# Column attention: the output product in 64x64 tiles and two banks, moved beside scores and value product

**Profiler page.** The page is one execution under the profiler, slowest core; times in us unless marked ns, Lnnn a source line. Parts: engine busy times, 40 slices in busy tenths (PEclk is TensorE's granted clock), DMA queues, the critical chain, the costliest instruction groups (busy, mean ns, idle before and its releaser), DMA issues.

```text
span 201.3 us, 8199 instructions
## 1 busy us (share of the span) xinstructions
PE 183.0 (91%) x3277; PEld 135.1 (67%) x3278; DVE 146.5 (73%) x353; ACT 100.8 (50%) x188; POOL 69.5 (35%) x106
## 2 busy tenths in 40 slices
PE   7779868999999899998999998999989999999872
PEld 2556446687777777676877777776868778776651
DVE  3467567779779779597697797696896987776841
ACT  0212346648366565556474574655574655745210
POOL 8412366712804614425228037145253250000000
PEclk9995799999999999999999999999999999999995
DMA  5910000000100100100100001001001000010011
GB/s 142 237 10 3 2 0 3 0 3 3 30 2 3 29 5 0 26 0 0 26 0 16 14 0 26 0 0 26 0 0 26 0 11 18 0 29 3 3 26 26
DMA packets 3777, 3.78 MB, mean 19 GB/s; under 512 B 1440, under 2 KB 3232, under 8 KB 3760
## 3 DMA queue, kind: packets, MB, share of 16 engines
q1 hardware_dynamic: 3088, 2.69, 5.8%
q10 hardware_dynamic: 640, 0.81, 1.7%
q0 software_dynamic: 32, 0.03, 0.1%
HBM read 1.96 MB, written 1.57 MB: 18 GB/s over the span
## 4 chain that ended last, share of the span: by engine, by line
PE 79%; ACT 7%; issue 5%; DVE 4%; POOL 3%; ACTq 0%; POOLq 0%; DVEq 0%
PE scores L712 14%; PE mix L731 12%; PE back_and_out L748 9%; PE proj L669 9%; PE back_and_out L758 9%; PE turned_scores L770 8%; PE proj L689 6%; PE proj L681 5%; ACT z_sb L368 5%; PE proj L660 3%; DVE gn_stats L417 2%; POOL group_avg L270 2%; PE mix L589 1%; ACT probsT L392 1%; PE scores L638 1%
## 5 line engine op out<-in xcount | busy, mean ns | idle before, releaser
L471 DVE TENSOR_REDUCE row_max<-scores 128x8 f32<-128x512 f32 x48 | 33.2, 692 | 28.8 <-PE scores L712 28.8
L731 PEld LDWEIGHTS mix<-v_sb,probsT 64*64 64x64 f32 x1536 | 29.8, 134 | 12.1 <-issue 9.3
L712 PE MATMUL scores<-z_sb,xt 64*64 64x256 f32 x384 | 31.8, 401 | 6.0 <-ACT z_sb L368 5.1
L478 DVE TENSOR_TENSOR shifts<-scores,row_max 128x512 f32<-128x512 f32 x48 | 33.2, 692 | 2.0
L731 PE MATMUL mix<-v_sb,probsT 64*64 64x33 f32 x1536 | 31.0, 219 | 2.1 <-ACT probsT L392 2.1
L392 ACT ACTIVATE probsT<-turned_scores 128x512 f32<-128x512 f32 x48 | 28.6, 597 | 7.9 <-PE turned_scores L770 6.9
L368 ACT ACTIVATE z_sb<-proj 128x512 f32<-128x512 f32 x45 | 24.4, 596 | 16.0 <-PE proj L669 16.0
L669 PE MATMUL proj<-xsplit,wz 128*128 128x512 f32 x90 | 28.3, 429 | 1.2 <-DVE xsplit L454 1.2
L770 PE MATMUL turned_scores<-ident,shifts 128*128 128x128 f32 x192 | 28.8, 273 | 0.0
L770 PEld LDWEIGHTS turned_scores<-ident,shifts 128*128 128x128 f32 x192 | 23.1, 140 | 3.1
L378 ACT ACTIVATE gate<-proj,half_bg 128x512 f32<-128x512 f32 x24 | 16.5, 686 | 17.4 <-PE proj L689 17.4
(11 more groups left out here) (119 smaller groups left out, 228.1 us busy)
## 6 DMA issues: line engine op xcount, KB each, us to landing
out_y<-x_sb SPq DMA_DIRECT2D x24, 64.0 KB, 2.0
x_sb<-in_x ACTq DMA_DIRECT2D x2, 256.0 KB, 4.6
x_sb<-in_x SPq DMA_DIRECT2D x2, 256.0 KB, 5.7
x_sb<-in_x SPq DMA_DIRECT2D x2, 128.0 KB, 6.4
x_sb<-in_x ACTq DMA_DIRECT2D x2, 128.0 KB, 6.7
wqk_in<-in_L_conv_wq SPq DMA_DIRECT2D x1, 64.0 KB, 6.7
wqk_in<-in_L_conv_wk SPq DMA_DIRECT2D x1, 64.0 KB, 6.8
w_in<-in_L_conv_wv SPq DMA_DIRECT2D x1, 64.0 KB, 6.5
```

Source lines behind the costliest of these rows:

```text
L471: nc.vector.reduce_max(row_max[:, k % 2, :].rearrange("p (h q) -> p h q", h=2), by_head, axis=AXIS.X).then_inc(max_ready, 1)
L478: nc.vector.tensor_tensor(shifts[:, k % 2, :, :, :].rearrange("p q h t -> p h q t"), by_head, row_max[:, k % 2, :].rearrange("p (h q) -> p ...
L712: done = nc.tensor.matmul(scores[r * S:r * S + S, h2, 0:HP * S].rearrange("p (q t) -> p q t", q=HP), xt[rows, b, c:c + S], z_sb[rows, b, : ...
L731: done = nc.tensor.matmul(mix[r * S:r * S + S, h2, q * VW:q * VW + VW], probsT[rows, kn % 2, q, r * S:r * S + S], v_sb[rows, b, r, t, q, : ...
```

**Starting point.**

- median of 3 runs: 203.44 us (203.22 to 203.5)
- the profiled execution's own time: 203.26 us
- its span: 201.3 us
- PE, PE weight loads: 183.0 us (91%), 135.1 us (67%)
- VectorE (DVE): 146.5 us (73%)
- ScalarE (ACT): 100.8 us (50%)
- GpSimd (POOL): 69.5 us (35%)
- mean granted clock of TensorE: 0.971
- chain that ended last: PE 79%, ACT 7%, issue 5%, DVE 4%, POOL 3%

**Computes.**

```python
def _L0_conv_ref(msa_act, msa_mask, ln_g, ln_b, wq, wk, wv, wg, bg, wo, bo):
    x = jnp.swapaxes(msa_act, -2, -3)
    mask = jnp.swapaxes(msa_mask, -1, -2)
    bias = (1000000000.0 * (mask - 1.0))[..., :, None, None, :]
    x = _layernorm(x, ln_g, ln_b)
    gate = jax.nn.sigmoid((x @ wg + bg).reshape(*shp, H, AC))
    q = (x @ wq).reshape(*shp, H, AC) * factor
    k = (x @ wk).reshape(*shp, H, AC)
    v = (x @ wv).reshape(*shp, H, AC)
    aff = jnp.einsum('brshc,brthc->brhst', q, k) + bias
    w = jax.nn.softmax(aff, axis=-1)
    out = jnp.einsum('brhst,brthc->brshc', w, v) * gate
    out = out.reshape(*shp, H * AC) @ wo + bo
    return jnp.swapaxes(out, -2, -3)

# _gn: group norm over 32 groups of channels
x = x + _L0_conv_ref(_gn(x), ...)
```

**Modification.** The output product of a tile is computed in 64x64 tiles, eight products in place of four: rows 0 to 63 of the contraction go to OUT[0], in the bank it had, rows 64 to 127 to OUT[1], in the right half of the second mix bank. It stands right behind scores, ahead of mix. In a group's first step output product and mix stand ahead of scores. VectorE adds both halves to x, one after the other, and does the low part of the split ahead of the row maximum in place of behind it.

```diff
--- before.py
+++ after.py
@@ -137,7 +137,7 @@
             ps("proj", 2), ps("scores", 2), ps("turned_scores", 1), ps("mix", 2), ps("back_and_out", 1))
         bank = [t[:, n, :] for t, banks in ((proj, 2), (scores, 2), (turned_scores, 1), (mix, 2), (back_and_out, 1))
                 for n in range(banks)]
-        PROJ, TURN, BACK, OUT = bank[0:2], bank[4], bank[7][:, 0:2 * P], bank[7][:, 2 * P:4 * P]
+        PROJ, TURN, BACK, OUT = bank[0:2], bank[4], bank[7][:, 0:2 * P], [bank[7][:, 2 * P:4 * P], bank[6][:, 2 * P:4 * P]]
 
 
         x_here = [sem(f"x_here{c}") for c in range(len(LOADS))]
@@ -167,7 +167,7 @@
         mixed, recip_ready, att_ready, att_turned, gated_ready, projected = (
             sem("mixed"), sem("recip_ready"), sem("att_ready"), sem("att_turned"), sem("gated_ready"),
             sem("projected"))
-        v_set, y_ready, stored = sem("v_set"), sem("y_ready"), sem("stored")
+        v_set, y_half, y_ready, stored = sem("v_set"), sem("y_half"), sem("y_ready"), sem("stored")
 
         block = ctx.enter_context(nc.Block())
 
@@ -458,20 +458,22 @@
                 dve.wait_ge(projected, TPG * (n + 1))
                 dve.wait_ge(norm_step, NORM_STEPS * (n + 1))
                 y = x_sb[:, bass.ds(n * TPG, TPG), :].rearrange("p t c -> p (t c)")
-                nc.vector.tensor_tensor(y, OUT[:, 0:TPG * C], y, op=ALU.add).then_inc(y_ready, 1)
+                nc.vector.tensor_tensor(y, OUT[1], y, op=ALU.add).then_inc(y_half, 1)
+                dve.wait_ge(y_half, n + 1)
+                nc.vector.tensor_tensor(y, OUT[0], y, op=ALU.add).then_inc(y_ready, 1)
 
             def iteration(it, first, last):
                 for k in range(TPI + (DRAIN if last else 0)):
                     j, g, i = TPI * it + k, GPI * it + k // TPG, k % TPG
                     if summed(k, first) is not None and k < TPI + DRAIN - 1:
                         add_to_x(GPI * it + summed(k, first))
+                    if i == 2 and k < TPI and not (last and k >= TPI - TPG):
+                        split_lo(it, k // TPG + 1)
                     if k < TPI:
                         dve.wait_ge(scores_done, j + 1)
                         by_head = scores[:, :, 0:HP * S].rearrange("p h (q t) -> p h q t", q=HP)
                         nc.vector.reduce_max(row_max[:, k % 2, :].rearrange("p (h q) -> p h q", h=2), by_head,
                                              axis=AXIS.X).then_inc(max_ready, 1)
-                        if i == 2 and not (last and k >= TPI - TPG):
-                            split_lo(it, k // TPG + 1)
                         dve.wait_ge(max_ready, j + 1)
                         if positive(j - 1):
                             dve.wait_ge(turned, j - 1)
@@ -695,7 +697,8 @@
                     j, g, i = TPI * it + k, GPI * it + k // TPG, k % TPG
                     uses = slot_uses(k, last)
 
-                    if k < TPI:
+                    def score():
+
                         b = (k // TPG) % 2
                         if i == 0:
                             for u in ("z2", "z3"):
@@ -713,6 +716,28 @@
                                     scores[r * S:r * S + S, h2, 0:HP * S].rearrange("p (q t) -> p q t", q=HP),
                                     xt[rows, b, c:c + S], z_sb[rows, b, :, c:c + S], start=True, stop=True)
                         done.then_inc(scores_done, 1)
+
+
+                    if k < TPI and i != 0:
+                        score()
+
+                    for kn in tiles_of(k, LAG_OUT, first, last):
+                        n = TPI * it + kn
+                        t = kn % TPG
+                        pe.wait_ge(gated_ready, n + 1)
+                        if first and n == 0:
+                            pe.wait_ge(wo_here, 16 * 2)
+                        if t == 0 and positive(GPI * it + kn // TPG):
+                            pe.wait_ge(y_ready, GPI * it + kn // TPG)
+                        pe.nop(nofuse=True)
+                        for h2 in range(2):
+                            for part in range(2):
+                                rows = slice(part * S, part * S + S)
+                                for r in range(2):
+                                    done = nc.tensor.matmul(OUT[part][r * S:r * S + S, t * C:t * C + C],
+                                                            gated[rows, kn % 2, h2, r * S:r * S + S],
+                                                            wo_sb[rows, h2, :], start=(h2 == 0), stop=(h2 == 1))
+                        done.then_inc(projected, 1)
 
                     for kn in tiles_of(k, LAG_MIX, first, last):
                         n = TPI * it + kn
@@ -732,22 +757,10 @@
                                                             probsT[rows, kn % 2, q, r * S:r * S + S],
                                                             v_sb[rows, b, r, t, q, :], start=True, stop=True)
                         done.then_inc(mixed, 1)
+                    if k < TPI and i == 0:
+                        score()
                     for u, later in uses[0]:
                         fill(u, it, k // TPG + later)
-
-                    for kn in tiles_of(k, LAG_OUT, first, last):
-                        n = TPI * it + kn
-                        t = kn % TPG
-                        pe.wait_ge(gated_ready, n + 1)
-                        if first and n == 0:
-                            pe.wait_ge(wo_here, 16 * 2)
-                        if t == 0 and positive(GPI * it + kn // TPG):
-                            pe.wait_ge(y_ready, GPI * it + kn // TPG)
-                        for h2 in range(2):
-                            for r in range(2):
-                                done = nc.tensor.matmul(OUT[r * S:r * S + S, t * C:t * C + C], gated[:, kn % 2, h2, r * S:r * S + S],
-                                                        wo_sb[:, h2, :], start=(h2 == 0), stop=(h2 == 1))
-                        done.then_inc(projected, 1)
 
                     for kn in tiles_of(k, LAG_BACK, first, last):
                         n = TPI * it + kn
```

**Outcome.** Run time went up by 2.7%.

The changed kernel took 209.3 us (median of 4 runs, 208.01 to 210.02) against 203.47 us for the kernel before, a ratio of 1.0271 with a 95% interval of 1.0211 to 1.0332. The profiled execution took 210.02 us, its span is 208.1 us.

What follows compares the result with a forecast made beforehand. TensorE, busy 91%, was not everywhere the limit; VectorE's stretch bounded group boundaries. Ten boundaries at 0.28 us slower gave 2.8 us, less 0.6 us for first group and drain: 205.6 us, range 200.8 to 208.2.

Steps and rivals of the forecast that it cites:

- 0.28 us had been forecast: At each of ten group boundaries: the net slowdown, 0.28 us, together 2.8 us.
- VectorE's stretch delays the output product: Group start: nearly gapless VectorE work, lengthened by second addition and early split, starts output product 0.7 us after scores' old start.
- the price of the product in 64x64 tiles beside others of that shape: Output product on TensorE: 16 records cost about 0.22 us instead of 0.38 us, 0.16 us less per step.
- what the first step gives back: A group's first step: 0.16 us saved on the output product, about 0.1 us on scores.
- the 0.1 us: Scores at a group's start: about 0.1 us saved without a change of tile shape.
- the first group and the drain: Both ends of the span: TensorE alone sets the pace there, so 0.6 us comes off the loss.
- the 7.7 us of the tiles: Output product in 48 steps: 0.16 us less each, 7.7 us if all counted; third and fourth steps' savings end in VectorE's stretch.

**Why the direction was right and the size wrong.**

The prediction was a slower kernel at 205.6 us with a range up to 208.2; the kernel took 209.3 us, against 203.47 us for the kernel ahead of the change ("before" in what follows). The loss forecast was 2.2 us, the measured one 5.8 us. A group of four tiles took 14.56 us in place of 13.97 us: 0.59 us more, where 0.28 us had been forecast.

**The main cause.** In a group's first step, output product and value product were put ahead of scores. The output product waits for VectorE's last gated rows and two additions to x, and scores, the row maximum and all that hangs on them wait behind it in TensorE's program order. In the changed kernel scores of a group's first tile began 1.84 us after the last z copy that they need. With scores put back to the front and all else of the change kept, the kernel took 204.08 us, and a group 14.03 us instead of 14.56 us: 0.53 of the 0.59 us that a group had lost.

**How the parts add up, per group.** With the new places and the early split, but the old tiles and one addition, a group took 14.51 us, 0.54 us more than before. Changed to the 64x64 tiles, still with one addition (half of the output product left out of the sum), it took 14.20 us, 0.31 us less. The second addition took 0.36 us (14.20 to 14.56 us). That is +0.59 us. The parts are prices along this path and not independent: the order costs 0.53 us with two additions (14.56 against 14.03 us) and 0.32 us with one (14.20 against 13.88 us). The early split is a small part: with the split put back behind the row maximum a group took 0.14 us less, and the kernel 208.29 us.

**Right: VectorE's stretch delays the output product.** The prediction held that VectorE runs almost without a gap from the third step to the end of the additions, and that the early split and the second addition would push the output product to 0.7 us past the point where scores started. From the start of the third step's scores, scores of the next group came after 7.17 us before (101.83 to 109.00); in the changed kernel the output product came after 7.98 us (104.47 to 112.45). That is 0.81 us. In the group behind it, where VectorE's additions start without a gap, it was 0.36 us (7.29 us before, 7.65 us from 119.19 to 126.84), and so on in turn: 0.59 us on average, somewhat less than forecast.

**Right: the price of the product in 64x64 tiles beside others of that shape.** The estimate was 0.22 us against 0.38 us. In a second step its rows start at 101.97 and the value product at 102.20, 0.23 us later; that step took 2.98 us in place of 3.12 us. The Trainium skill, TensorEngine Tiling (Array Packing), Key Properties, says that a change of tiling mode drains the engine, and the trace of the kernel before agrees: the next product came 0.43 to 0.46 us after the start of the value product where it had the same 64x64 shape, and 0.54 to 0.60 us after it where it had another.

**Wrong: what the first step gives back.** This is the step that failed: 0.16 us for the output product and 0.1 us for scores were counted as savings of the first step. It saved nothing. From its first product to the next tile's scores it took 3.71 us (112.45 to 116.16), against 3.64 us before (109.00 to 112.64), and 3.77 us against 3.59 us in the next group. Two things took the place of the saving. Output product and value product together stood 0.82 us ahead of scores, and 0.89 us in the next group, where their prices beside work of their own shape (0.22 and 0.44 us) give 0.66 us; what makes the difference there, no run isolated. Scores went on for 0.47 us before the next product, 0.49 us before, so the 0.1 us, for which the prediction had no row, was 0.02 us. And the gate products now wait for ScalarE's copy of v, which empties the bank that they write (read from the rows and the program; no run isolated this wait). They stood 0.92 us behind the start of that copy before (111.08 to 112.00), with the output product in between; now nothing is in between, and they start 0.65 us behind it in every group (114.84 to 115.49), once the first copy, 0.6 us long, is over. From v products to gate products that is 1.75 us in place of 2.06 us: taking out 0.38 us of output product gave 0.31 us. The kernel with scores first and one addition shows the same 0.65 us, and its first steps took 3.57 to 3.76 us, against 3.58 to 3.69 us before, so the first step gives nothing back with either order.

So the sum for this group is 0.81 + 0.07 - 0.12 (second step, 3.03 us in place of 3.15 us) = 0.76 us, for the next one 0.36 + 0.18 - 0.16 = 0.38 us, and on average 0.57 us, not 0.28 us.

**Wrong: the first group and the drain.** 0.6 us were to come back there, since TensorE alone would set the pace. From VectorE's first sum of squares to its third, the first groups' stretch (27.80 to 50.24 us, 27.13 to 49.66 us before), only 0.1 us did, and in the drain the span grew by 1.8 us. 0.45 us of it are the last second addition. Most of the rest is clock: from the additions of the last-but-one group to those of the last it took 8.49 us (195.71 to 204.20), at a mean granted clock of 0.69, against 7.18 us before, at 0.90. The kernel with scores put first has the same order in the drain, since no scores are left there, and the same 1.44 us wait for the additions, but its clock stood at 1.00 to the last product, and the same stretch took 7.29 us (190.89 to 198.18). So 1.2 us of the profiled execution went to the half clock. Where the clock falls is not the same in all executions; the four executions of the change had a mean clock of 0.953 to 0.975 and took 208.01 to 210.02 us.

**Where the 7.7 us of the tiles went.** That was 0.16 us in each of 48 steps. In a second step 0.12 to 0.16 us of it stayed, in a first step nothing, as above, and in the third and fourth it ended in VectorE's stretch, as the prediction had it: in a fourth step the output product, now ahead of value product, turn back and z products, stood until 108.58 for gated rows that ended at 108.44.

**The second addition** is not a fixed price. It was worth 0.36 us per group with scores behind it, and 0.15 us with scores first, where it runs beside them. Cutting both additions to one column brought 203.94 us and 14.16 us per group, 0.40 us less than the change and still 0.19 us more than before: with two additions of 0.16 us in place of one of 0.42 us, the gated rows and the place in the order remain.

What stays open: a form of the change with a single addition but complete output was not found. The Trainium skill, TensorEngine Tiling (Array Packing), Gotcha 1: PSUM Pressure, says that different row tiles cannot access one bank at the same time, which is why the 64x64 form needs two banks and so two reads; no run here shows it. The empty instruction ahead of the output product was never taken out; the kernel with scores first and one addition still had it and took 201.09 us, with groups 0.09 us shorter than before.

**What to carry to other kernels.**

A wait at the head of an engine's order holds everything behind it: before putting a product ahead of another to fill an idle time, compare the moments at which both become ready, not their lengths. Here the idle 0.46 us ended when z was there, and the filler's own input came 0.9 us later. And a product that is taken out of its place may have covered another wait: here the output product stood between v products and gate products, and without it the gate products wait for ScalarE's copy of v. Look at what stands on either side in the old order as well as in the new.

**What the runs showed of the hardware.**

- The same output product took 0.38 us in 128x64 tiles between products of other shapes, and 0.23 to 0.26 us as twice as many records of 64x64 directly behind scores of that shape. At a group's start, behind an idle time, it took 0.37 us in one group and 0.25 us in the next, and 0.82 and 0.89 us together with the value product.
- A VectorE addition of 128x1 took 0.16 us and one of 128x256 0.42 us; TensorE began 0.11 to 0.15 us after the end of the one that it waited for.
- Executions of one kernel spread: twelve of 13 of the kernel before lay between 201.86 and 203.76 us, one at 205.23 us. So the length of a group in the middle of the span, where the clock was 1.00, told kernels apart better than one time did.
- In the drain the clock of TensorE fell to 0.50 after a window with 1.56 of 3 us busy, and cost 1.2 us; in the kernel with scores first an equally busy window (1.56 of 3 us) in the same steps was followed by windows at 1.00.
